# Stacked attention operand: content rows moved next to the rope rows, clearing of the gap removed

## The chip, the cores and the metric

One NeuronCore of a Trainium2 chip runs the whole program. The metric is the device time of one execution in microseconds (us). The profiled execution has a span (first to last instruction) and a time of its own; both are given below beside the median of the timed runs.

## What is computed

A transformer block with adaptive layer norm, for 8 samples of 512 tokens and 256 features, all in float32:

```
mod = (silu(c) @ wmod)            # sa, ca, ga, sb, cb, gb per sample
h = layernorm(x) * (1 + ca) + sa
x = x + ga * attention(h)         # 16 heads of 16, latent q and kv
h = layernorm(x) * (1 + cb) + sb
x = x + gb * ffn(h)               # silu(h W1) * (h W3), Hadamard transform, W2
```

In the attention each head's query and key are a content part of 16 and a rope part of 16 that all heads share, so `scores = (q_c . k_c + q_r . k_r) / sqrt(32)`, then a softmax over 512 keys and the product with the values.

## The kernel before

The program is written by hand for five engines with semaphores between them. `on(engine, body)` runs an attention pipeline: a FIRST body that prepares sample 0, then one body for each sample. A body has 16 steps (4 groups of 4 heads, 4 tiles of 128 queries or keys each). In each step TensorE interleaves four max tiles (L582: scores with the queries on the partitions, of which VectorE takes row maxima at L916) and four score tiles (L590: the same with the keys on the partitions and the maximum subtracted by one more row; ScalarE exponentiates at L714). The max tiles run six steps ahead of the score tiles, so the FIRST body has max tiles in its steps 10 to 15 and no score tile. Between them stand small tasks of the neighbouring samples: transposes (`hT`, L484), projections (`kvrope`, `q`, `k`, `v`, L478), the transpose of the maxima (`maxT`, L541) and the probabilities times values (L504). `body2` then runs the feed-forward part.

**The stacked operand.** Products of float32 values are made from a rounded high part and a low rest, three products for each pair. For the scores they are stacked along the contraction: `stack[g]` is 128 partitions by 4 heads by (query, key) by 512 tokens, 16 KB on each partition. Rows 0 to 47 hold the rope part (three pieces of 16 rows, the same for all heads), copied there by GpSimd in `copy_rope` (L1041) from `rope_rows`, which six small transfers fill (L324, through L316). Rows 64 to 111 hold the content part (three pieces of 16 rows), brought by three 256 KB transfers of `load_stack` (L334, through L316) for each group and sample. Row 112 (`MROW`) holds the negated maxima for the queries (ScalarE's transfer at L747) and ones for the keys. Rows 48 to 63 hold nothing. A max tile contracts rows 0 to 111, a score tile rows 0 to 112. So that the unused rows are zero, `clear_hole` (L1032) sets rows 0 to 63 of each `stack[g]` to zero once: three of these on GpSimd's queue right after the ones of `v_ones` (L987) and ahead of `deviation(0)` (L994, L996: variance plus epsilon to the power -0.5 for sample 0), the fourth in the FIRST body ahead of the first two rope copies, behind a wait for the second half of the modulation, since `stack[3]` shares its memory with `wmod_sb`.

**What stands around them.** VectorE normalises sample 0 (`xn`, L822, four instructions) when `rstd` is there, then evacuates the modulation (L816); TensorE transposes `xn` (L484) after both. GpSimd then makes low parts: of the small weights (L1050), of h (L1012), and the rope (L1073 to L1077), after which SyncE issues the rope transfers and, in its queue order, the loads of stack 0, the ones of stack 3, the loads of stack 1, those of stack 2 once `k1` is split (L941), the gates, the samples 2 to 7 of x (L411) and the loads of stack 3. VectorE's queue in the FIRST body has the guarded gates (L832 to L838), the statistics of sample 1 (L793) and the low parts of `q1` and `k1` (L941), in this order, ahead of the first row maximum.

Of the kernel before, what the change touches and what calls it, by code (L numbers as in the profile page):

```python
# [30 lines left out]
def adaln_block(nc, x_in, first_in, wmod, wq_in, wb_in, w1t, w3t, w2t, trig_in, hada_in, out):  # L31
    f32 = mybir.dt.float32
# [5 lines left out]
    P = 128  # L38
# [3 lines left out]
    HD = trig_in.shape[0] // 4  # L42
# [5 lines left out]
    NG = HEADS // J  # L48
    STEPS = NG * TT
    LEAD = 6  # L50
    PART = 2 * HD
    CONTENT_AT = P // 2
    MROW = CONTENT_AT + 3 * HD
    SCALE = float(1.0 / (2 * HD) ** 0.5)
    EPS = 1e-5
# [12 lines left out]
    sem = lambda name: ctx.enter_context(nc.semaphore(name))  # L68
# [3 lines left out]
    with ctx:  # L72
# [43 lines left out]
        def layer(*tensors):  # L116
# [18 lines left out]


        _, wmod_sb, wq_raw, wb_raw, _, hid_lo = layer(
            ("places_0_to_2", [P, (NG - 1) * J * 2 * S], f32), ("wmod_sb", [P, DT, 6 * D + 2 * D], f32),
            ("wq_raw", [P, 2 * D], f32), ("wb_raw", [P, 4 * D], f32), ("rest_of_probs", [P, 2 * J * S - 6 * D], f32),
# [6 lines left out]
        mod_psum, mod_sb = sem("mod_psum"), sem("mod_sb")  # L146
        wq_psum, w_hi_done, w_lo_done, wq_lo_done = (sem(n) for n in ("wq_psum", "w_hi_done", "w_lo_done", "wq_lo_done"))
        gate_psum, gate_step, gate_sb, gates_sent = (sem(n) for n in ("gate_psum", "gate_step", "gate_sb", "gates_sent"))
        consts, ones_set, holes_clear = sem("consts"), sem("ones_set"), sem("holes_clear")

        stats_done, aggr_done, eps_added, rstd_done = (sem(n) for n in ("stats_done", "aggr_done", "eps_added", "rstd_done"))
        centred, xn_done, mod_copied = sem("centred"), sem("xn_done"), sem("mod_copied")
# [124 lines left out]
        def wait(engine, semaphore, value):  # L277

            if not isinstance(value, int) or value > 0:
                engine.wait_ge(semaphore, value)  # L280
# [22 lines left out]
        def _(sp):  # L303
# [10 lines left out]
            def move(to, source, signals):  # L314

                sp.dma_start(to.bitcast(f32), source.bitcast(f32)).then_inc(signals, 16)  # L316
# [9 lines left out]
            def load_stack(n, g, before):  # L326
# [5 lines left out]
                for part, (one, two) in enumerate(((Q_HI, K_HI), (Q_HI, K_LO), (Q_LO, K_HI))):  # L332
                    to = CONTENT_AT + HD * part
                    move(stack[g][to:to + HD, :, :, :].rearrange("p j a s -> p (j a s)"),  # L334
# [651 lines left out]
        def _(pool):  # L986
# [3 lines left out]
            def deviation(n):  # L990

                wait(pool, aggr_done, TT * (n + 1))
                wait(pool, xn_done, 2 * n)
                nc.gpsimd.tensor_tensor(var_eps[:, :], mean_var[:, :, 1], eps_c[:, :], ALU.add).then_inc(eps_added, 1)  # L994
                wait(pool, eps_added, n + 1)
                nc.gpsimd.tensor_tensor(rstd[:, :], var_eps[:, :], half_c[:, :], ALU.pow).then_inc(rstd_done, 1)  # L996

            def normalise(n, at):

                wait(pool, rstd_done, n + 1)  # L1000
                for i in range(2):
                    tiles = slice(2 * i, 2 * i + 2)
                    nc.gpsimd.tensor_tensor(xn[:, tiles, :], x[:, at, tiles, :],
                                            mean_var[:, tiles, 0:1].to_broadcast([P, 2, D]), ALU.subtract).then_inc(centred, 1)
                    wait(pool, centred, 2 * (n - 1) + (i + 1))
                    nc.gpsimd.tensor_tensor(xn[:, tiles, :], xn[:, tiles, :],
                                            rstd[:, tiles].rearrange("p (t o) -> p t o", o=1).to_broadcast([P, 2, D]), ALU.mult).then_inc(xn_done, 1)

            def h_lo_parts(n):
                for i in range(DT):  # L1010
                    wait(pool, h_hi_done, DT * n + i + 1)
                    nc.gpsimd.tensor_tensor(h_lo[:, i, :], h_raw[:, i, :], h_hi[:, i, :].bitcast(f32), ALU.subtract).then_inc(h_lo_done, 1)  # L1012

            def normalise_attn(n, i):

                wait(pool, inv_loaded, 16 * (DT * n + i + 1))
                nc.gpsimd.tensor_tensor(attn[:, i, :], attn[:, i, :], inv[:, i, :], ALU.mult).then_inc(norm_done, 1)

            def attn_lo_part(n, i):
                wait(pool, attn_hi_done, DT * n + i + 1)  # L1020
                wait(pool, y_gated_done, 2 * n)
                nc.gpsimd.tensor_tensor(attn_lo[:, i, :], attn[:, i, :], attn_hi[:, i, :].bitcast(f32), ALU.subtract).then_inc(attn_lo_done, 1)

            def add_attention(n, i):

                wait(pool, y_gated_done, 2 * n + i + 1)
                here = x[:, n, 2 * i:2 * i + 2, :]
                nc.gpsimd.tensor_tensor(here, here, y_gated[:, 2 * i:2 * i + 2, :], ALU.add).then_inc(x1_done, 1)

            def clear_hole(g):  # L1030

                nc.gpsimd.memset(stack[g][0:CONTENT_AT, :, :, :].bitcast(f32), 0.0).then_inc(holes_clear, 1)  # L1032

            def copy_rope(n, g, before):

                wait(pool, rope_staged, STAGED * (n + 1))
                if before:
                    wait(pool, sc_full, TILES * (n - 1) + J * TT * (g + 1))
                if n == 0:
                    wait(pool, holes_clear, g + 1)  # L1040
                nc.gpsimd.tensor_copy(stack[g][0:3 * HD, :, :, :],  # L1041
                                      rope_rows.bitcast(f32).rearrange("p (o a) s -> p o a s", o=1).to_broadcast([3 * HD, J, 2, S])).then_inc(rope_copied[g], 1)

            for g in range(NG - 1):
                clear_hole(g)
            deviation(0)

            for i, (lo, raw, hi) in enumerate(((wkr_lo, wkr_raw, wkr_hi), (wb_lo, wb_raw[:, :], wb_hi))):
# [3 lines left out]
            def copy_v(n, g, waits):  # L1052

                wait(pool, v_evac, 2 * (n + 1))
                if waits:
                    wait(pool, pv_done, STEPS * (n - 1) + TT * (g + 1))
                new = v_new[:, :, J * HD * g:J * HD * (g + 1)].rearrange("p t (j d) -> p t j d", j=J)
                place = v_ones[:, :, J * g:J * (g + 1), :, :]
                nc.gpsimd.tensor_tensor(place[:, :, :, :, 0], new, place[:, :, :, :, 1], ALU.mult).then_inc(v_ready, 1)

            def body(k):
                if k.cur:
                    copy_v(k.b, NG - 1, k.prev)
                    copy_rope(k.b, NG - 1, k.prev)
                h_lo_parts(k.b + 1)
                if k.prev:
                    attn_lo_part(k.b - 1, 0)
                if k.nxt:

                    wait(pool, rope_staged, STAGED * (k.b + 1))  # L1070
                    wait(pool, rope_mul, 2 * (k.b + 2))
                    turned = rope_c[0:PART, :]
                    nc.gpsimd.tensor_tensor(r_hi[:, :], turned, rope_s[:, :], ALU.add).then_inc(rhi_done, 1)  # L1073
                    wait(pool, rhi_done, k.b + 2)
                    nc.gpsimd.tensor_tensor(turned, turned, rope_s[:, :], ALU.add).then_inc(rope_added, 1)
                    wait(pool, rope_added, k.b + 2)
                    nc.gpsimd.tensor_tensor(r_lo[:, :], turned, r_hi[:, :].bitcast(f32), ALU.subtract).then_inc(rlo_done, 1)  # L1077
                if k.kinds == FIRST:
                    pool.wait_ge(mod_psum, 2)
                    clear_hole(NG - 1)  # L1080
                    for g in range(2):
                        copy_rope(0, g, False)
                    pool.wait_ge(ones_set, 16 * NG)
                if k.prev:
                    normalise_attn(k.b - 1, 1)
                    attn_lo_part(k.b - 1, 1)
                if k.cur and k.nxt:
                    for g in range(2):
                        copy_rope(k.b + 1, g, True)
                if k.nxt:  # L1090
                    deviation(k.b + 2)
                    normalise(k.b + 2, k.normalised[0])
                if k.ffn:
                    for i in range(DT):
                        pool.wait_ge(w3_hi_done, i + 1)
                        nc.gpsimd.tensor_tensor(w3_lo[:, i, :], w3_raw[:, i, :], w3_hi[:, i, :].bitcast(f32), ALU.subtract).then_inc(w3_split, 1)
                if k.prev:
                    for i in range(2):
                        add_attention(k.b - 1, i)
                if k.nxt:  # L1100
                    copy_rope(k.b + 1, 2, k.cur)
                    for g in range(NG - 1):
                        copy_v(k.b + 1, g, k.cur)
                if k.cur:
                    normalise_attn(k.b, 0)
                if k.ffn:
                    attn_lo_part(k.b, 0)

            on(pool, body)


# [72 lines left out]
```

## Time and profile before

| | us |
|---|---|
| median of three timed runs | 860.49 (860.36 to 860.83) |
| profiled execution, its own time | 857.46 |
| span of the profiled execution | 855.7 |
| TensorE busy | 811.5 (95%) |
| weight loads of TensorE busy | 549.2 (64%) |
| VectorE busy | 524.8 (61%) |
| ScalarE busy | 457.0 (53%) |
| GpSimd busy | 406.2 (47%) |

The span has a start-up of some 70 us, the attention bodies to about 570 us and the feed-forward part to the end. In the rows below, a line of the timeline gives the start in us, the length in us, the engine, the line of the kernel, the operation and its tiles, and in brackets how long the engine sat idle before it and what ended that. DVE is VectorE, ACT ScalarE, POOL GpSimd, SPq the queue of SyncE. PEld is a weight load, PE a matmul; both overlap, so the distance between the starts of two matmuls is what one takes.

### The profile page before, as it was taken

To read this page: it belongs to the slowest core of one execution; us is meant where nothing else is said; L and a number is where in the kernel's file an instruction comes from. 1 tells how busy PE (TensorE), PEld (TensorE's weight loads), DVE (VectorE), ACT (ScalarE), POOL (GpSimd) and SP (SyncE) were. 2 spreads that over 40 slices of the span, in tenths; PEclk is the share of its full clock that TensorE was granted. 3 is DMA by queue.
4 is the path that set the end of the run, shared out by engine and by line. 5 is a ranking of instruction groups with operands and counts; after the bars stand their busy time and mean duration, and the time that the engine had idled before them with its cause. 6 is when DMAs were issued, how large, how long until landed. Compare 5 with 4: busy or idle time off the path is not lost.

```text
span 855.7 us, 12423 instructions
## 1 busy us (share of the span) xinstructions
PE 811.5 (95%) x4324; PEld 549.2 (64%) x4324; DVE 524.8 (61%) x923; ACT 457.0 (53%) x853; POOL 406.2 (47%) x306
## 2 busy tenths in 40 slices
PE   2778999999999999999999999999999999999997
PEld 2435555565565565565555554457898988989887
DVE  2476777877867777777777767477334343343332
ACT  1205677767767767767767767664133242242321
POOL 7573555465466366366366474137414234133211
PEclk9957999999999999999999999999999999999999
DMA  5295364464454554544644647200001001001010
GB/s 176 37 157 116 54 98 59 80 83 64 77 78 63 83 72 66 88 66 70 87 62 71 89 58 148 91 20 20 31 1 31 30 1 31 0 31 31 0 32 25
DMA packets 40529, 52.99 MB, mean 62 GB/s; under 512 B 12360, under 2 KB 23880, under 8 KB 40480
## 3 DMA queue, kind: packets, MB, share of 16 engines
q1 hardware_dynamic: 40224, 52.11, 35.6%
q8 instruction: 27, 0.44, 0.3%
q10 hardware_dynamic: 256, 0.26, 0.2%
q14 instruction: 22, 0.18, 0.1%
HBM read 16.39 MB, written 4.47 MB: 24 GB/s over the span
## 4 chain that ended last, share of the span: by engine, by line
PE 80%; DMA 7%; ACT 6%; DVE 3%; POOL 2%; issue 2%; SPq 0%; ACTq 0%; POOLq 0%; DVEq 0%
PE ps L478 30%; PE ps L590 13%; PE ps L504 12%; PE ps L582 11%; PE ps L650 11%; DMA stack<-neg_max 6%; ACT probs L714 3%; PE ps L484 1%; POOL stack L1032 1%; PE ps L541 1%; ACT h_hi L673 1%; DMA w_raw<-w2t 1%; ACT h_raw L668 1%; ACT neg_max L745 1%; ACT pv_sb L678 1%
## 5 line engine op out<-in xcount | busy, mean ns | idle before, releaser
L916 DVE TENSOR_REDUCE maxima<-ps 128x1 f32<-128x512 f32 x512 | 320.0, 682 | 101.6 <-PE ps L582 99.4
L714 ACT ACTIVATE probs<-ps 128x512 f32<-128x512 f32 x512 | 273.0, 608 | 122.0 <-PE ps L590 121.8
L590 PE MATMUL ps<-stack 113*128 113x512 f32 x512 | 217.4, 428 | 9.9 <-DMA stack<-neg_max 8.6
L582 PE MATMUL ps<-stack 112*128 112x512 f32 x512 | 208.9, 415 | 1.3 <-DVE maxima L916 1.3
L590 PEld LDWEIGHTS ps<-stack 113*128 113x128 f32 x512 | 96.7, 190 | 142.1 <-ACT probs L714 68.4
L504 PE MATMUL ps<-probs,v_ones 128*32 128x512 f32 x1024 | 136.4, 605 | 0.0
L764 ACT ACTIVATE silu_sb<-ps 128x512 f32<-128x512 f32 x64 | 38.3, 598 | 164.0 <-PE ps L478 164.0
L1041 POOL CAST stack<-rope_rows 48x4096 fp32r<-48x4096 f32 x32 | 115.7, 3619 | 13.2 <-DMA rope_rows<-r_hi 9.6
L582 PEld LDWEIGHTS ps<-stack 112*128 112x128 f32 x512 | 99.9, 196 | 24.2 <-DVE maxima L916 7.4
L957 DVE TENSOR_TENSOR hid<-ps,silu_sb 128x512 f32<-128x512 f32 x64 | 44.2, 690 | 93.3 <-PE ps L478 86.7
L1012 POOL TENSOR_TENSOR h_lo<-h_raw,h_hi 128x512 fp32r<-128x512 f32 x32 | 40.9, 1288 | 95.7 <-ACT h_hi L673 95.4
L478 PE MATMUL ps<-h_hi,w_hi 128*128 128x512 f32 x256 | 80.8, 397 | 0.0
L478 PE MATMUL ps<-h_hi,w_lo 128*128 128x512 f32 x256 | 80.4, 395 | 0.0
L478 PE MATMUL ps<-h_lo,w_hi 128*128 128x512 f32 x256 | 80.2, 394 | 0.0
L650 PE MATMUL ps<-w_hi,hid_hi 128*128 128x256 f32 x256 | 72.5, 283 | 2.1 <-DVE hid_lo L960 2.1
L650 PE MATMUL ps<-w_lo,hid_hi 128*128 128x256 f32 x256 | 72.4, 283 | 0.0
L650 PE MATMUL ps<-w_hi,hid_lo 128*128 128x256 f32 x256 | 72.4, 283 | 0.0
L1132 POOL TENSOR_TENSOR x<-x,h_raw 128x256 f32 (+1 forms) x32 | 22.6, 739 | 79.0 <-DVE h_raw L982 79.0
L478 PEld LDWEIGHTS ps<-h_lo,w_hi 128*128 128x128 f32 x256 | 48.3, 188 | 11.3
L478 PEld LDWEIGHTS ps<-h_hi,w_lo 128*128 128x128 f32 x256 | 48.2, 188 | 11.2
L982 DVE TENSOR_TENSOR h_raw<-ps,gate_now 128x256 f32<-128x256 f32 x32 | 11.5, 419 | 70.8 <-PE ps L650 70.8
L478 PEld LDWEIGHTS ps<-h_hi,w_hi 128*128 128x128 f32 x256 | 47.2, 189 | 10.7 <-issue 0.8
(109 smaller groups left out, 1028.5 us busy)
## 6 DMA issues: line engine op xcount, KB each, us to landing
stack<-parts SPq DMA_DIRECT2D x96, 256.0 KB, 7.5
x<-x_in SPq DMA_DIRECT2D x8, 512.0 KB, 10.7
attn<-pv_sb SPq DMA_DIRECT2D x32, 128.0 KB
inv<-inv_dram SPq DMA_DIRECT2D x16, 256.0 KB
out<-x SPq DMA_DIRECT2D x7, 512.0 KB, 3.1
gate_now<-gates_dram SPq DMA_DIRECT2D x16, 128.0 KB, 4.3
wmod_sb<-wmod SPq DMA_DIRECT2D x1, 1024.0 KB, 10.0
rope_rows<-r_hi SPq DMA_DIRECT2D x32, 32.0 KB, 2.0
```

The source lines that it names most:

```text
L478: last = nc.tensor.matmul(dst, a, b, start=start and i == 0, stop=i == n_terms - 1)
L504: last = nc.tensor.matmul(ps[2 * HD * j:2 * HD * (j + 1), PVB, :], v_ones[:, pt, J * pg + j, :, :].rearrange("p d o -> p (d o)"), probs[:, ...
L582: nc.tensor.matmul(ps[:, MAXB + max_turn[at], :], stack[mg][0:MROW, j, 0, qt * P:(qt + 1) * P], stack[mg][0:MROW, j, 1, :], start=True, st ...
L590: nc.tensor.matmul(ps[:, SCB + sc_turn[at], :], stack[g][0:MROW + 1, j, 1, kt * P:(kt + 1) * P], stack[g][0:MROW + 1, j, 0, :], start=True ...
L650: last = nc.tensor.matmul(ps[:, OB + t, 0:D], h[:, m, rows], w[:, m, :], start=m == 0 and i == 0, stop=m == HT - 1 and i == 2)
L714: nc.scalar.activation(probs[:, s % 2, j, :], ps[:, SCB + sc_turn[J * s + j], :], ACT.Exp, scale=SCALE).then_inc(exp_done, 1)
L764: nc.scalar.activation(silu_sb[:, m % 2, :], ps[:, GB + m % 2, :], ACT.Silu).then_inc(silu_done, 1)
L916: nc.vector.tensor_reduce(out=maxima[mg % 2][:, qt, j:j + 1], in_=ps[:, MAXB + max_turn[at], :], axis=AX.X, op=ALU.max).then_inc(max_free, 1)
L957: nc.vector.tensor_tensor(hid[:, m % 2, :], ps[:, UB + m % 2, :], silu_sb[:, m % 2, :], ALU.mult).then_inc(hid_done, 1)
L1012: nc.gpsimd.tensor_tensor(h_lo[:, i, :], h_raw[:, i, :], h_hi[:, i, :].bitcast(f32), ALU.subtract).then_inc(h_lo_done, 1)
L1041: nc.gpsimd.tensor_copy(stack[g][0:3 * HD, :, :, :], rope_rows.bitcast(f32).rearrange("p (o a) s -> p o a s", o=1).to_broadcast([3 * HD, J ...
L1132: nc.gpsimd.tensor_tensor(here, here, y_gated[:, t, :], ALU.add).then_inc(res_done, 1)
```

## The change

Content rows start at row 48 in place of 64, so the stacked operand has rows 0 to 47 (rope), 48 to 95 (content) and 96 (maxima and ones). No row is unused, and the clearing, its semaphore and the two waits that belonged to it are gone. A max tile contracts 96 rows and a score tile 97. Everything else, the number of transfers and their sizes too, is as before.

```diff
-    CONTENT_AT = P // 2
+    CONTENT_AT = 3 * HD
     MROW = CONTENT_AT + 3 * HD
@@
-        consts, ones_set, holes_clear = sem("consts"), sem("ones_set"), sem("holes_clear")
+        consts, ones_set = sem("consts"), sem("ones_set")
@@
-            def clear_hole(g):
-
-                nc.gpsimd.memset(stack[g][0:CONTENT_AT, :, :, :].bitcast(f32), 0.0).then_inc(holes_clear, 1)
-
             def copy_rope(n, g, before):
 
                 wait(pool, rope_staged, STAGED * (n + 1))
                 if before:
                     wait(pool, sc_full, TILES * (n - 1) + J * TT * (g + 1))
-                if n == 0:
-                    wait(pool, holes_clear, g + 1)
@@
-            for g in range(NG - 1):
-                clear_hole(g)
             deviation(0)
@@
                 if k.kinds == FIRST:
-                    pool.wait_ge(mod_psum, 2)
-                    clear_hole(NG - 1)
                     for g in range(2):
                         copy_rope(0, g, False)
```

## Rows read from the trace of the kernel before

**Rows 1.** Windows: length, busy (count) per engine, granted clock, DMA share, GB/s

```profile
200.00:260.00 60.00, 59.51 (x317) 34.73 (x318) 45.38 (x79) 41.37 (x80) 33.37 (x25) 1.00 0.52 76
70.00:73.00 3.00, 3.00 (x9) 2.51 (x10) 1.38 (x2) 1.20 (x2) 0.00 (x0) 0.50 1.06 110
```

**Rows 2.** Timeline of the first 20 us, all engines

```profile
2.59 10.41 POOL L1032 MEMSET stack<- 64x4096 f32 x3
...
6.93 0.38 DVE L802 BATCH_NORM_AGGREGATE mean_var<-stats 128x2 f32<-128x6 f32 x4
...
7.86 3.55 PE L443 MATMUL ps<-silu_ct,wmod_sb 128*128 128x8 f32 x16 [7.86 <-DMA wmod_sb<-wmod]
10.52 1.04 ACT L664 CAST wb_hi<-wb_raw 128x1024 fp32r<-128x1024 f32 x1 [6.72 <-DMA wb_raw<-wb_in]
13.05 0.20 POOL L994 TENSOR_TENSOR var_eps<-mean_var,eps_c 128x4 f32<-128x4 f32 x1
...
14.32 0.73 POOL L1050 TENSOR_TENSOR wkr_lo<-first,wkr_hi 128x256 fp32r<-128x256 f32 x1
14.39 3.80 DVE L822 TENSOR_SCALAR xn<-x,mean_var,rstd 128x256 f32<-128x256 f32 x4 [7.08 <-POOL rstd L996]
15.01 2.39 POOL L1050 TENSOR_TENSOR wb_lo<-wb_raw,wb_hi 128x1024 fp32r<-128x1024 f32 x1
...
18.41 1.12 PE L484 MATMUL ps<-first,xn 128*128 128x128 f32 x4 [7.00 <-DVE mod_t L816]
```

**Rows 3.** Timeline of VectorE, the second and the last of the four xn instructions

```profile
15.12 2.42 DVE L822 TENSOR_SCALAR xn<-x,mean_var,rstd 128x256 f32<-128x256 f32 x1
...
17.79 0.40 DVE L822 TENSOR_SCALAR xn<-x,mean_var,rstd 128x256 f32<-128x256 f32 x1
```

**Rows 4.** Timeline of 37 to 50 us: fourth clearing, gates, k1, first maxima

```profile
37.20 3.51 POOL L1032 MEMSET stack<- 64x4096 f32 x1 [3.66 <-PE ps L443]
...
38.05 2.93 DVE L834 TENSOR_SCALAR inv<-inv 8x512 f32<-8x512 f32 x1
...
40.65 3.78 POOL L1041 CAST stack<-rope_rows 48x4096 fp32r<-48x4096 f32 x1
...
41.73 3.25 DVE L838 SCALAR_TENSOR_TENSOR inv<-inv 8x512 f32<-8x512 f32 x1
...
46.93 0.80 PE L478 MATMUL ps<-kv,wb_hi 128*128 128x512 f32 x1 [5.37 <-DVE parts L941]
...
49.71 3.07 DVE L916 TENSOR_REDUCE maxima<-ps 128x1 f32<-128x512 f32 x5
```

**Rows 5.** Transfers issued 36.73 and 38.7: KB each, us to landing

```profile
rope_rows<-r_hi SPq DMA_DIRECT2D x1, 32.0 KB, 1.9
...
stack<-parts SPq DMA_DIRECT2D x1, 256.0 KB, 8.1
```

**Rows 6.** Chain of waits at 64 us, and the first score tile in the timeline

```profile
64.02 5.89 DMA stack<-neg_max
...
69.94 0.80 PE L590 MATMUL ps<-stack 113*128 113x512 f32 x1 [3.32 <-DMA stack<-neg_max]
```

**Rows 7.** Timeline of TensorE: matmuls of 64 and 128 rows, and of 112 and 113

```profile
247.63 0.38 PE L478 MATMUL ps<-wb_hi,kv 128*128 128x256 f32 x1
...
247.94 0.38 PE L478 MATMUL ps<-wb_lo,kv 64*128 64x256 f32 x1
...
250.06 0.40 PE L582 MATMUL ps<-stack 112*128 112x512 f32 x1
250.30 0.40 PE L590 MATMUL ps<-stack 113*128 113x512 f32 x1
```

**Rows 8.** Groups by shape, 70 to 513 us: busy us, mean ns, idle before

```profile
L582 PEld LDWEIGHTS ps<-stack 112*128 112x128 f32 x451 | 86.0, 191 | 14.9 <-DVE maxima L916 0.6
...
L478 PEld LDWEIGHTS ps<-wb_lo,kv 64*128 64x128 f32 x28 | 5.1, 183 | 5.3 <-issue 3.5
```

**Rows 9.** Waits of TensorE over the span: us in total, times, longest

```profile
PE ps L590 <- DMA stack<-neg_max: 8.6, 8, 3.3
```

## The prediction

> **What bounds the kernel now.** I read the windows first. In the attention bodies TensorE is busy 59.51 of 60 us while GpSimd has 33 and VectorE 45 [rows 1], so there a GpSimd instruction less is worth nothing, and only what a max or score tile costs TensorE counts. The start-up is the opposite: TensorE waits there for a chain of small steps. So I read its timeline in order of time and asked of each wait what ended it.
>
> First stretch, to 18.4 us: the statistics of sample 0 are complete at 6.93 + 0.38 = 7.31 us, but GpSimd is inside three clearings from 2.59 to 13.0 us, and the two tiny instructions that make `rstd` start at 13.05. TensorE's first transposes start at 18.41, after 7.00 us of idleness [rows 2]. Second stretch, 37 to 50 us: the gates on VectorE take 2.93 and 3.25 us for 8 by 512 values, and the matmul of `k1` waits 5.37 us behind them [rows 4]. After it come the max tiles, the first transfer of maxima and, at 69.94, the first score tile [rows 6]. From there everything follows at TensorE's pace.
>
> **Part 1: three clearings ahead of `deviation(0)` go.** They are 10.41 us of GpSimd [rows 2], of which not all is path. `var_eps` can start at about 7.35 in place of 13.05, gain 5.7. From its start to the start of `xn` are 14.39 - 13.05 = 1.34 us (`xn` follows `rstd`), so `xn` starts at 8.7. What is late next? Before, `xn` took 3.80 us in four instructions: the last took 0.40, but the second (from 15.12) took 2.42 and ended at 17.54, just after `wb_lo` on GpSimd ended at 15.01 + 2.39 = 17.40, and the first ended as the second began, just after `wkr_lo` ended at 15.05 [rows 2, 3]. So VectorE stood still while GpSimd had these. Now `wkr_lo` still follows `rstd` (0.73 us, to 9.4), but `wb_lo` needs the cast `wb_hi` that ends at 10.52 + 1.04 = 11.56, so it runs from 11.6 to 14.0, after `xn`. The other three take about 0.35 each, and `xn` is done at 9.4 + 1.1 = 10.5. Then the modulation is late: its 16 matmuls wait for their weights' transfer and end at 7.86 + 3.55 = 11.41; two small VectorE instructions (0.24 us) follow, and the transposes start at about 11.7. **Term 1: 18.41 - 11.7 = 6.7 us**, not 10.4. If VectorE and GpSimd do not part as I think, it is 5.7, the shift of `rstd` alone. From the transposes on the steps to 37 us (h, its low part, rope, `q0`) wait for each other and for no transfer, so they shift as a block; `wb_lo` is out of GpSimd's way at 14.0, while the first low part of h is asked for at about 11.7 + 2.6 = 14.3 (a transpose of 1.1 us and two ScalarE instructions ahead of it).
>
> The Trainium skill ("SBUF — State Buffer", section "SBUF: two separate sides") has a rule on this: VectorE, in some of its modes, and GpSimd share a port pair that one of them holds for a whole instruction while the other blocks fully. The two xn instructions that end just after GpSimd's agree with it. Were the long xn instructions slow for a reason of their own, the shift would be 5.7 and not 6.7.
>
> **Part 2: the fourth clearing goes.** From here I use the old times; all are 6.7 us earlier in the new kernel. The clearing held GpSimd from 37.20 to 40.71, and L834, started at 38.05, ended at 40.98; L838 started at 41.73 and ended at 44.98, when the first rope copy had ended at 44.43 and the second had just begun [rows 4]. So L834 needs about 0.3 us by itself. Without the clearing it ends near 38.4, and L836 (0.7 us) near 39.1. The rope copy then starts when its rows have landed: the last of six small transfers was issued at 36.73 and took 1.9 us [rows 5], so 38.65, and it is 3.78 us long, to 42.4. L838 now starts just behind it and is held until 42.4; it ends near 42.9 in place of 44.98. The statistics and the low part of `q1` keep their 1.95 us (44.98 to 46.93), so `k1` starts at 44.9: 2.0 earlier. If L838 is not held, `k1` could start at 43, limited by `q1` itself. But stack 0 has to be there too: its third load, issued at about 38.7, took 8.1 us [rows 5] and landed at 46.8, and its issue is bound to the rope transfers, which shift by term 1 and no more. From the start of `k1` to the first row maximum are 49.71 - 46.93 = 2.8 us (its matmuls, its two halves, the low one ahead of the maximum in VectorE's queue); from 44.9 that gives 47.7. A tile that starts at 46.8 is ready at 47.6, so the load just doesn't decide. The first maximum moves from 49.71 to about 47.8. **Term 2: 1.9 us** at this point.
>
> **Part 3: from the maxima to the first score tile.** The sequence of row maxima is unchanged, so the transfer of the first negated maxima is issued 1.9 us earlier, at 62.1. It took 5.89 us and landed as the x loads before it drained (the samples 2 to 7 are in the same engines) [rows 6]. If its length stays, all of 1.9 us survives. If it lands only when the x loads are through, it depends on them: their issue also moves with `k1`, but the stack loads ahead of them fill the engines without a gap, and I estimate 1.4 us from the one gap of the loads of stack 2. If nothing of it moves, term 2 is zero. I take 1.7, between 1.4 and 1.9.
>
> **Part 4: the rows of the tiles.** 1,024 tiles have 96 or 97 rows in place of 112 or 113. The tiles come 0.24 us apart for 512 columns [rows 7], and a weight load of 112 rows takes 191 ns, one of 64 rows 183 [rows 8]. Time goes by columns here: I take 0, with bounds of -1 us (1 ns for each tile) and +1 us. TensorE's activity is the same in the new form, and I take the clock to behave alike.
>
> **Part 5: transfers.** The content loads keep their size and their 16 partitions each; I take 0. The score tiles wait for the maxima 8.6 us in all, 3.3 of it at the first [rows 9], so loads that are quicker by enough would give at most the 5.3 us of the other seven waits, and slower ones cost about as much; I keep both outside the forecast, the first as rival (b).
>
> **Part 6: the clock.** At 70 to 73 us, behind the wait that ends at 69.94, TensorE is still granted half (1.2 GHz); in the bodies it is granted all of 2.4 GHz [rows 1, 6]. Each microsecond by which the rise comes later or earlier costs or gives some 0.5 us, since 512 columns take 512 / 1.2 GHz = 0.43 us in place of 0.24. Where it falls in the shifted kernel can't be read from this trace; I take 0 and keep +-2 us (also for an earlier rise in the first 40 us, where gaps between matmuls become shorter).
>
> **Sum.** 6.7 + 1.7 = 8.4 us. Against the profiled execution: 857.46 - 8.4 = 849.1 (span 847.3). The median of the runs is 3.03 us above that execution, so the forecast for the median is 860.49 - 8.4 = 852.1. The clearings add up to 13.9 us; 5.5 us of that lies beside other waits.
>
> **Rivals.**
> (a) **The array is cut differently.** Here time is lost. The trace shows what a change between two row sizes costs: the matmuls of `v`, 128 rows then 64 rows, come 0.31 us apart though they have 256 columns, while 512 columns of alternating 112 and 113 rows come 0.24 apart, and 256 would be 0.12 [rows 7]. If 96 rows (three strips of 32) counted as a size of its own and 97 rows as the full array, every tile would pay between 0.31 - 0.24 = 0.07 us and 0.31 - 0.12 = 0.19 us, times 1,024 tiles: 72 to 195 us, 924 to 1,047 us in all; I name 985. It decides from 97 against 96 rows, in every step of every body. Against it: 112, 113 and 128 rows alternate now without cost, and nothing is smaller than 65 rows. The Trainium skill ("TensorEngine Tiling (Array Packing)", sections "Available Configurations" and "Key Properties") says that changing the mode drains the engine, and lists row sizes of 128, 64 and 32 only. By that list 96 rows stay in the full mode and nothing is lost. Chance 5%.
> (b) **Transfers overlap better.** The content pieces go to rows 48, 64 and 80 in place of 64, 80 and 96. If the first and the third shared a way into the memory before and don't now, the loads ahead of each transfer of maxima finish sooner and the seven waits of 5.3 us go: 852.1 - 5.3 = 846.8. For it: 256 KB each 2.4 us apart is 110 GB/s, with the transfer engines busy all the time (share 1.06) [rows 1], so something limits them. Against: the three go one after the other, so they hardly meet. The Trainium skill ("SBUF — State Buffer", Door 1: The DMA port swizzle) has such a rule: rows below 64 and from 64 on lie on different ports, and rows 32 apart within a half share one, so the pieces at 64 and 96 shared their ports and those at 48, 64 and 80 don't. Chance 7%.
> (c) **The gain stops at the first score tile.** The maxima land with the end of the x loads, or the start is held by something else, and only 5.7 to 6.7 us stay: 853.8 to 854.8. It lies inside the range, and its 18% are counted with the forecast's.
> (d) **The clearing covered other waits entirely**, so that less than 1.7 us is left: 860. Against it: TensorE's 7.00 us of idleness are ended by the chain that they head. Chance 3%.
>
> **How the numbers follow.** Forecast 65% and (c) 18%, together 83%; (b) 7%, (a) 5%, (d) 3%; 2% for slower loads or weaker clock that cost more than the gain. The range reaches from the forecast less an early clock (852.1 - 2 - 1 = 849.1) to 5.7 us of gain with a late clock (854.8 + 1.5 = 856.3); it leaves out (b), (a) and (d). About 0.2% (1.7 us) is what a measurement can tell from no change. Faster by more: 90%. Within: 3%. Slower: 7%.
>
> **What the new profile would show.** `var_eps` at 7.4 us, `xn` with a total of 1.8 us, transposes at 11.7; L834 at 0.3 us; the first score tile at 69.94 - 8.4 = 61.5 us; tiles 0.24 us apart as before and weight loads of 190 ns; waits for the maxima as before. A first score tile earlier than 60.5 or later than 64, or a distance other than 0.24, would show a step wrong; so would a TensorE that turns fast much later than 3.5 us after that tile.

## The result, and the profile after

| | before | changed |
|---|---|---|
| median of nine runs, us | 860.71 (858.3 to 863.46) | 851.88 (848.71 to 856.98) |
| ratio, 95% interval | | 0.9905 (0.9878 to 0.9931) |
| profiled execution, us (span) | 857.46 (855.7) | 848.71 (846.9) |
| GpSimd busy, us | 406.2 | 391.9 |
| TensorE busy, us | 811.5 | 811.4 |

The changed kernel is 8.8 us faster by the medians (5.9 to 10.5 by the interval); the forecast was 8.4 us (852.1, range 849.1 to 856.3). GpSimd is relieved of 14.3 us, and TensorE's work is the same to 0.1 us.

The timeline of the first 20 us of the changed kernel, all engines, against [rows 2, 3]:

```profile
6.40 0.38 DVE L802 BATCH_NORM_AGGREGATE mean_var<-stats 128x2 f32<-128x6 f32 x4
6.93 0.20 POOL L994 TENSOR_TENSOR var_eps<-mean_var,eps_c 128x4 f32<-128x4 f32 x1 [4.38 <-DVE mean_var L802]
...
7.91 3.56 PE L443 MATMUL ps<-silu_ct,wmod_sb 128*128 128x8 f32 x16 [7.91 <-DMA wmod_sb<-wmod]
...
8.27 1.78 DVE L822 TENSOR_SCALAR xn<-x,mean_var,rstd 128x256 f32<-128x256 f32 x4 [1.49 <-POOL rstd L996]
...
11.60 2.34 POOL L1042 TENSOR_TENSOR wb_lo<-wb_raw,wb_hi 128x1024 fp32r<-128x1024 f32 x1 [2.66 <-ACT wb_hi L664]
11.81 1.11 PE L484 MATMUL ps<-first,xn 128*128 128x128 f32 x4 [0.35 <-DVE mod_t L816]
...
18.40 0.63 PE L478 MATMUL ps<-h_hi,wkr_lo 128*128 128x512 f32 x2
18.86 0.63 PE L478 MATMUL ps<-h_lo,wkr_hi 128*128 128x512 f32 x2
```

`var_eps` waits for the statistics now and no longer for a clearing, `xn` takes 1.78 us in place of 3.80 because `wb_lo` comes after it, and the transposes start at 11.81, right behind the modulation's matmuls. The last two rows bring something new: two matmuls of 512 columns in 0.46 us, the pace that TensorE has in the bodies at its full level of 2.4 GHz. Before, the same two took 0.86 us, the pace of 1.2 GHz (timeline of TensorE of the kernel before):

```profile
25.45 1.05 PE L478 MATMUL ps<-h_hi,wkr_lo 128*128 128x512 f32 x2
26.31 1.05 PE L478 MATMUL ps<-h_lo,wkr_hi 128*128 128x512 f32 x2
```

The granted clock reads 1.00 in both stretches.

The timeline of 28 to 40 us, against [rows 4]:

```profile
28.91 0.41 DVE L834 TENSOR_SCALAR inv<-inv 8x512 f32<-8x512 f32 x1
...
30.08 0.68 DVE L838 SCALAR_TENSOR_TENSOR inv<-inv 8x512 f32<-8x512 f32 x1
...
30.89 7.13 POOL L1035 CAST stack<-rope_rows 48x4096 fp32r<-48x4096 f32 x2 [5.20 <-DMA rope_rows<-r_hi]
...
33.39 0.79 PE L478 MATMUL ps<-kv,wb_hi 128*128 128x512 f32 x1 [1.40 <-DVE parts L941]
...
38.94 4.17 PE L582 MATMUL ps<-stack 96*128 96x512 f32 x7 [4.04 <-DMA stack<-parts]
...
39.78 3.08 DVE L916 TENSOR_REDUCE maxima<-ps 128x1 f32<-128x512 f32 x5 [3.52 <-PE ps L582]
```

The gates take 0.41 and 0.68 us in place of 2.93 and 3.25. `k1` waits 1.40 us in place of 5.37. But the bracket of the first max tile names what is late next: 4.04 us of waiting for the content loads of stack 0.

The waits of TensorE over the span, against [rows 9], with the new one:

```profile
PE ps L443 <- DMA wmod_sb<-wmod: 7.9, 1, 7.9
PE ps L590 <- DMA stack<-neg_max: 7.1, 9, 3.1
PE ps L582 <- DMA stack<-parts: 4.0, 1, 4.0
```

The chain of waits and the first score tile, against [rows 6]; then windows of the clock's rise and of a body, against [rows 1] (columns as there), and two tiles of a body, against [rows 7]:

```profile
54.08 5.62 DMA stack<-neg_max
```

```profile
59.74 0.79 PE L590 MATMUL ps<-stack 97*128 97x512 f32 x1 [3.05 <-DMA stack<-neg_max]
```

```profile
61.00:64.00 3.00, 3.00 (x10) 2.41 (x10) 1.82 (x3) 1.92 (x4) 0.00 (x0) 0.50 1.10 135
65.00:67.00 2.00, 2.00 (x16) 0.86 (x14) 1.39 (x3) 1.86 (x4) 1.28 (x1) 1.00 0.86 96
190.00:250.00 60.00, 59.62 (x323) 34.44 (x322) 45.98 (x81) 41.98 (x82) 34.05 (x24) 1.00 0.53 78
```

```profile
299.91 0.40 PE L582 MATMUL ps<-stack 96*128 96x512 f32 x1
300.15 0.39 PE L590 MATMUL ps<-stack 97*128 97x512 f32 x1
```

The first score tile comes at 59.74 in place of 69.94, 10.2 us earlier. Not all of it reaches the end. The full clock comes about 5.2 us behind that tile in place of some 3.6, and at the first group of probabilities times values (65.97 in place of 75.47) 9.5 us are left. At the first matmul of the output product of the feed-forward part (588.30 in place of 597.06) it is 8.8; part of that is a new wait of 0.43 us at 579.41 for a low part on GpSimd. The tiles themselves are 0.24 us apart as before.

### The profile page after: what moved, and what is told of

The parts are those of the page before. It is cut to its first block, busy times and chain, and to the rows that moved or that the text cites. A ratio compares the mean times of both kernels' runs of the same rounds, so it can differ in the third digit from the quotient of the medians.

```text
span 846.9 us, 12416 instructions
## 1 busy us (share of the span) xinstructions
PE 811.4 (96%) x4324; PEld 548.2 (65%) x4324; DVE 516.5 (61%) x923; ACT 456.8 (54%) x853; POOL 391.9 (46%) x302
## 4 chain that ended last, share of the span: by engine, by line
PE 79%; DMA 8%; ACT 6%; DVE 2%; POOL 2%; issue 1%; SPq 1%; ACTq 0%; POOLq 0%; DVEq 0%
PE ps L478 27%; PE ps L590 14%; PE ps L504 12%; PE ps L582 11%; PE ps L650 11%; DMA stack<-neg_max 6%; ACT probs L714 3%; PE ps L484 1%; PE ps L541 1%; DMA stack<-parts 1%; ACT h_hi L673 1%; DMA wmod_sb<-wmod 1%; ACT neg_max L745 1%; DVE maxima L916 1%; ACT h_raw L668 1%
## 5 line engine op out<-in xcount | busy, mean ns | idle before, releaser
L590 PE MATMUL ps<-stack 97*128 97x512 f32 x512 | 217.8, 429 | 8.2 <-DMA stack<-neg_max 7.1
L582 PE MATMUL ps<-stack 96*128 96x512 f32 x512 | 209.9, 417 | 5.1 <-DMA stack<-parts 4.0
L590 PEld LDWEIGHTS ps<-stack 97*128 97x128 f32 x512 | 97.2, 191 | 140.4 <-ACT probs L714 65.5
L582 PEld LDWEIGHTS ps<-stack 96*128 96x128 f32 x512 | 100.4, 197 | 29.7 <-DVE maxima L916 8.6
L478 PE MATMUL ps<-h_hi,w_hi 128*128 128x512 f32 x256 | 80.8, 397 | 0.0
L478 PE MATMUL ps<-h_hi,w_lo 128*128 128x512 f32 x256 | 80.4, 395 | 0.0
L478 PE MATMUL ps<-h_lo,w_hi 128*128 128x512 f32 x256 | 80.2, 394 | 0.0
L478 PEld LDWEIGHTS ps<-h_lo,w_hi 128*128 128x128 f32 x256 | 48.3, 189 | 11.4
L478 PEld LDWEIGHTS ps<-h_hi,w_lo 128*128 128x128 f32 x256 | 48.3, 188 | 11.2
L478 PEld LDWEIGHTS ps<-h_hi,w_hi 128*128 128x128 f32 x256 | 47.2, 189 | 10.7 <-issue 0.8
```

The source lines that it names most:

```text
L478: last = nc.tensor.matmul(dst, a, b, start=start and i == 0, stop=i == n_terms - 1)
L582: nc.tensor.matmul(ps[:, MAXB + max_turn[at], :], stack[mg][0:MROW, j, 0, qt * P:(qt + 1) * P], stack[mg][0:MROW, j, 1, :], start=True, st ...
L590: nc.tensor.matmul(ps[:, SCB + sc_turn[at], :], stack[g][0:MROW + 1, j, 1, kt * P:(kt + 1) * P], stack[g][0:MROW + 1, j, 0, :], start=True ...
```

## The experiments

The first question was what the rows give and what each clearing takes. Four kernels ran together on one chip, with the kernel before at 860.91 us.

**e1: the new rows, all clearings kept.** The edit to the changed kernel (`clear_rows` is `clear_hole` for rows 0 to 47, with its semaphore and the waits put back):

```diff
+            for g in range(NG - 1):
+                clear_rows(g)
             deviation(0)
...
                 if k.kinds == FIRST:
+                    pool.wait_ge(mod_psum, 2)
+                    clear_rows(NG - 1)
```

> The new rows (content at 48, maxima at 96) with all four clearings and their waits put back; they now set rows 0 to 47 and take the same time, since it goes by the 4,096 elements of a partition. If the whole gain comes from the clearings: ratio 1.000 (0.998 to 1.002) to the kernel before, transposes at 18.4 us, first score tile at 69.9. If the 96 rows or the other landing places of the transfers give something (the rival with 7%): waits for the maxima shorter by several us and a ratio of 0.994 to 0.997.

860.93 us, ratio 0.9991 (0.9962 to 1.002). The rows give nothing that can be measured, which here means less than some 3 us. The transposes are at 18.40 us again. But the first score tile came at 74.5 us, not at 69.9, in a profiled execution of 861.6 us of span: the start of one and the same work can be some us longer. That needed an explanation.

**e2: only the three clearings ahead of the deviation kept** (the first two added lines of e1).

> The changed kernel with only the three clearings ahead of the first deviation put back. Theory: the first stretch returns (transposes at 18.4 us), the second keeps its gain, in which the gates take 0.4 and 0.7 us and the first max tile then waits for the third load of stack 0, so about 2.0 us of gain are left: ratio 0.9975 to the kernel before, first score tile at 67.9. Rival, that the clock of TensorE in the start made the second gain: it would be gone too, ratio 1.000.

860.06 us, ratio 0.9988 (0.9954 to 1.0022), first score tile at 73.65. The interval holds the 0.9975 of the theory and the 1.000 of its rival, so the time decides nothing. The profiled execution shows that the step itself failed there: L834 was expected at 0.4 us and the tile at 67.9 (timeline of e2):

```profile
38.73 7.33 POOL L1040 CAST stack<-rope_rows 48x4096 fp32r<-48x4096 f32 x2 [5.19 <-DMA rope_rows<-r_hi]
...
39.62 2.99 DVE L834 TENSOR_SCALAR inv<-inv 8x512 f32<-8x512 f32 x1
...
43.35 3.25 DVE L838 SCALAR_TENSOR_TENSOR inv<-inv 8x512 f32<-8x512 f32 x1
```

The rope copy takes GpSimd just before L834 and holds VectorE as the clearing did. In the changed kernel's profile the gates were through 0.1 us ahead of the copy. Which comes first depends on how fast TensorE had been until then.

**e3: only the fourth clearing kept** (the last two added lines of e1).

> The changed kernel with only the fourth clearing put back (ahead of the first rope copies). Theory: transposes at 11.8 us as in the changed kernel, L834 held to the end of the clearing (about 2.9 us), the first row maximum about 2 us later than in the changed kernel: first score tile at 61.8 and a gain of 6.6 to 7.5 us, ratio 0.992. Rival, that only the third load of stack 0 decides (it lands at 38.9 us either way): no loss, ratio 0.990, first score tile at 59.8.

854.94 us, ratio 0.992 (0.989 to 0.9949), which holds the 0.992 of the theory and the 0.990 of its rival. L834 took 2.93 us, as the theory has it; the first score tile came at 67.19, later than both had said.

**e4: the changed kernel again.**

> The changed kernel unaltered, as the reference on the same chip for the other three, and for where TensorE's clock rises: the same program, so the first score tile at 59.7 us. If the clock's rise is a matter of chance, it stands at another place than 64.9 us here and the span moves by about half of that difference; if it follows the program, it stands there again.

850.71 us, ratio 0.9914 (0.9879 to 0.9949); first score tile at 60.78 us, clock back at about 65.8, 5 us behind it as before. Up to 18 us, e3 and e4 issue the same work, but not at the same pace (timelines of TensorE, e3 and then e4):

```profile
19.31 1.05 PE L478 MATMUL ps<-h_hi,wkr_lo 128*128 128x512 f32 x2
20.16 1.05 PE L478 MATMUL ps<-h_lo,wkr_hi 128*128 128x512 f32 x2
```

```profile
19.46 0.62 PE L478 MATMUL ps<-h_hi,wkr_lo 128*128 128x512 f32 x2
19.92 0.63 PE L478 MATMUL ps<-h_lo,wkr_hi 128*128 128x512 f32 x2
```

Two matmuls in 0.85 us in e3 and in 0.46 us in e4: TensorE runs at 1.2 GHz in one and at 2.4 in the other. From the first transposes to the first matmul of `k0` (L478, kv) it is 17.5 us in e3 and 13.4 in e4 and in the changed kernel. The runs of e4 lay between 847.85 and 860.23 us, those of the kernel before between 854.93 and 863.93. The mean granted clock of each run goes with its time: in e2 the two shortest of twelve runs (854.05 and 854.71 us) had 0.978, the two longest (863.77 and 865.9) 0.972 and 0.969. The new theory: the spread is the clock in the start.

**e5 and e6: the waits of the start filled.** The edit, in e5 (the changed kernel) and with other counts in e6 (the kernel before: 30 more behind the first modulation, 22 ahead of step 9 and none ahead of step 10):

```diff
+        busy = sb("busy", [P, 112], f32r)
...
+            def keep_busy(count):
+                for _ in range(count):
+                    nc.tensor.matmul(ps[0:112, SCB + 2, 0:448], busy[:, :],
+                        busy[:, :].rearrange("p (o s) -> p o s", o=1).to_broadcast([P, 4, 112]), start=True, stop=True)
+            keep_busy(18)
             pe.wait_ge(silu_c, 1)
...
+                    if k.kinds == FIRST:
+                        keep_busy({1: 4, 3: 5, 4: 11, 8: 3, 9: 6, 10: 18}.get(s, 0))
...
+                        if k.kinds == SECOND and s == 0 and j == 0:
+                            keep_busy(14)
```

> The changed kernel with extra matmuls of 448 columns on a small constant tile, results unread, put into the waits of TensorE in the start: 18 before the first modulation, 4, 5, 11, 3, 6 and 18 ahead of steps 1, 3, 4, 8, 9 and 10 of the FIRST body, 14 ahead of the first score tile. Theory: the spread of runs over some 10 us comes from where TensorE's clock rises in the first 75 us. Kept busy it is at the full level from about 10 us and again behind the first score tile, so the runs lie within 4 us and at or below the lowest of the changed kernel (847.9): ratio 0.983 to 0.986. Rival, that the spread has another cause (transfers): the same spread, ratio 0.991 or worse by the extra work.

> The kernel before with the same kind of extra matmuls (18, then 30 behind the first modulation, 4, 5, 11, 3 and 22 ahead of steps 1, 3, 4, 8 and 9, 14 ahead of the first score tile). It gives what the change is worth at an equal clock. Theory: the runs lie within 4 us around 854 to 856, and e5 is 7 to 8 us below (6.7 of the first stretch, the rest of the second). Rival, that the change's gain is mostly an earlier rise of the clock: e5 and e6 within 5 us of each other.

e5: 848.12 us (846.44 to 849.47), ratio 0.9865 (0.9832 to 0.9898). e6: 855.73 us (853.87 to 858.71), ratio 0.9955 (0.9931 to 0.9979). The six runs of e5 and the twelve of e6 lie within 3.0 and 4.8 us, in place of 12.4 (e4, twelve runs) and 10.0 (the kernel before on the same chip, 23 runs), and the kernel before got 4.0 us faster (859.76 beside e6) by work that computes nothing. For the changed kernel the intervals of e5 and e4 overlap, and e5 missed its 0.983 to 0.986 narrowly, as e6 missed its 4 us. In both profiles TensorE has the full level before the first score tile (timeline and window of e6, with the granted clock 1.00 in the third column from the end; e5 has it from 59.1 us, the tile is at 60.10), while in the kernel before, the changed kernel and e4 it comes only behind that tile:

```profile
66.24 0.51 PE L603 MATMUL ps<-stack 113*128 113x512 f32 x1 [0.45 <-DMA stack<-neg_max]
```

```profile
66.00:66.50 0.50, 0.26 (x1) 0.26 (x2) 0.00 (x0) 0.00 (x0) 0.00 (x0) 1.00 1.09 348
```

So a large part of the spread is the clock. It is steadier and not steady: the granted clock is 0.50 from 43 to 59 us in e5 and from 52 to 61 us in e6. The medians of e5 and e6 differ by 7.6 us: that is the change at a steadier clock, as the theory had it (7 to 8), and its rival (under 5) falls.

**e7: rope transfers from ScalarE's queue**, to bring the loads of stack 0 forward:

```diff
-                    stage_rope(k.b + 1)
+                    if k.kinds != FIRST:
+                        stage_rope(k.b + 1)
...
+                            if k.kinds == FIRST and s == 5:
+                                act.wait_ge(rlo_done, 1)   # then the same six transfers by nc.scalar.dma_start
```

> The changed kernel, with the six rope transfers of sample 0 issued from ScalarE's queue (behind its cast for k0) in place of SyncE's, so that the loads of stack 0 are issued 2.0 us earlier, at 27.5 in place of 29.5 us. Theory: the first max tile waits only for the third of these loads, so it starts at 36.9 in place of 38.9 us and the first score tile at 57.7 in place of 59.7 (with the clock as in the profiled changed kernel); ratio to before 0.989, 2.0 us below the changed kernel. Rival, that the first transfer of maxima ends with the x loads: the first max tile earlier, the first score tile no earlier than 58.8.

Both the theory and its rival missed: 860.25 us, ratio 0.9997 (0.9969 to 1.0026). The timeline of e7:

```profile
28.73 2.24 SPq L316 DMA_DIRECT2D stack<-parts  x3
...
30.96 2.04 ACTq L712 DMA_DIRECT2D rope_rows<-r_hi  x1
...
39.45 7.13 POOL L1042 CAST stack<-rope_rows 48x4096 fp32r<-48x4096 f32 x2 [12.52 <-DMA rope_rows<-r_hi]
...
43.18 4.14 PE L583 MATMUL ps<-stack 96*128 96x512 f32 x7 [3.66 <-POOL stack L1042]
```

The small rope transfer that is alone takes 1.9 us [rows 5]. Issued behind the big loads of another queue it was there after 8.4 us, and the first max tile waited for the rope copy instead. Here a second queue did not get past the first one's backlog. ScalarE's issues also held `v0` back (its copy starts at 33.04 in place of 29.19).

**e8: the low parts of the small weights after xn**, in the kernel before:

```diff
                 pool.wait_ge(w_hi_done, i + 1)
+                pool.wait_ge(xn_done, 2)
```

> The kernel before, with GpSimd's two low parts of the small weights held back until xn is done. Theory (VectorE's xn instructions were held by these two): xn takes 1.4 to 1.8 us in place of 3.80 and the first transposes start at 16.2 us in place of 18.4. Rival (the xn instructions are slow by themselves): 3.8 us, 18.4.

The timeline of e8:

```profile
14.39 1.38 DVE L822 TENSOR_SCALAR xn<-x,mean_var,rstd 128x256 f32<-128x256 f32 x4 [7.59 <-POOL rstd L996]
...
15.99 1.11 PE L484 MATMUL ps<-first,xn 128*128 128x128 f32 x4 [3.94 <-DVE mod_t L816]
```

`xn` takes 1.38 us and the transposes start 2.4 us earlier: VectorE had been held by GpSimd's two instructions. The one time taken, 860.39 us (span 858.6), does not show it; it is a single run, and the first score tile was at 69.92, where it had been. The first transfer of maxima was issued 1.2 us earlier (62.86) and took that much longer. The profiles in which the first score tile waits for this transfer show a pattern. The x loads move data at about 350 GB/s; when that rate ends tells when they are through:

| | issued before the x loads are through, us | first score tile after the issue, us |
|---|---|---|
| changed, e4, e6 | 6.9, 6.8, 6.9 | 5.7, 5.6, 5.6 |
| before | 5.0 | 5.9 |
| e8 | 4.6 | 7.1 |
| e3, e1, e2 | 4.0, 4.0, 3.9 | 7.7, 9.0, 8.0 |
| e7 | 2.7 | 10.1 |

The loads of stack 3 are issued right behind the x loads, so this table cannot tell the two apart.

**e9: the x loads, and with them the loads of stack 3 behind them in the queue, after the first transfer of maxima**, in the changed kernel:

```diff
+                    sp.wait_ge(max_loaded, 16)
                     for b in range(2, B):
                         sp.dma_start(x[:, b, :, :], ...
```

> The changed kernel, with SyncE's loads of the samples 2 to 7 of x held back until the first transfer of maxima has landed. In the runs so far that transfer took 5.6 us when issued 6.8 us before these loads were through, and 7.1 to 10.1 when issued 4.6 to 2.7 us before. Theory: the x loads and the loads of stack 3 behind them are what it waits for. Without them it takes 2 to 3 us, the first score tile waits less than 0.5 us and starts at 56.7 us (2.5 to 3 us earlier), and slow starts no longer lose more: ratio 0.986 to the kernel before. Rival (it is slow by itself, a few large packets to one partition): 5.6 us as before, no gain.

The timeline of e9, where SyncE's wait shows the landing:

```profile
53.83 1.19 ACTq L748 DMA_DIRECT2D stack<-neg_max  x1
55.85 4.44 SPq L412 DMA_DIRECT2D x<-x_in  x6
56.23 0.63 PE L591 MATMUL ps<-stack 97*128 97x512 f32 x1
```

The transfer takes 2.0 us and the first score tile has no wait at all and starts 3.5 us earlier (0.3 of it from an earlier start). 848.59 us (845.66 to 853.75), ratio 0.9887 (0.985 to 0.9925): the mechanism is as expected, but the interval holds the 0.986 of the theory and the changed kernel's 0.9905, so a gain in time is not shown. In this execution the waits for later maxima were 6.0 us in place of 4.0, and 1.8 us went to the load of a feed-forward weight, so part of it was given back.

**e10: e5 and e9 together**, without the 14 matmuls ahead of the first score tile.

> e9 with the extra matmuls of e5, less the 14 ahead of the first score tile. Theory: both gains add, since one is the clock of the start and the other a transfer: 848.1 - 3 = 845 us, ratio 0.983, runs within 4 us. Rival: without the wait ahead of the first score tile nothing is left for the clock to gain, and the ratio stays at 0.9865.

846.39 us (844.78 to 849.77), ratio 0.9858 (0.9825 to 0.9891). It has the lowest median of all, 5.5 us below the changed kernel, which was timed in another group of runs. The ratio lies nearer to the 0.9865 of the rival than to the 0.983 of the theory, and its interval and that of e5 overlap: whether the two gains add is not settled.

**e11: e6 with the new rows**, that is e1 at a steadier clock.

> e6 (the kernel before with extra matmuls) with the new rows and all four clearings kept, so that it differs from e6 by the rows alone, at a steadier clock. Theory: 855.7 us as e6, within 1.5 us. Rival (the rows or the landing places are worth something by themselves): 851 to 853 us.

855.78 us (853.24 to 859.72) against 855.73 of e6. The rows and the landing places are worth nothing that shows, now to some 2 us. The twelve runs spread over 6.5 us, more than those of e6.

**e12: e11 without the fourth clearing.**

> e11 without the fourth clearing: the three clearings ahead of the first deviation kept, the new rows, the extra matmuls of e6. It prices the fourth clearing at a steadier clock, where e2 could not. Theory: with TensorE fast the gates come just ahead of the first rope copy and take 0.4 and 0.7 us; the first max tile then waits for the third load of stack 0, at 44.8 us in place of 45.3, the first row maximum comes 1.2 us earlier: 854.5 us. Rival (as in e2): the rope copy takes the place of the clearing, L834 takes 2.9 us again, and the time stays at 855.7.

852.6 us (852.36 to 855.4), ratio 0.991 (0.9882 to 0.9939). The timeline of e12:

```profile
34.75 0.42 DVE L850 TENSOR_SCALAR inv<-inv 8x512 f32<-8x512 f32 x1
...
35.92 0.68 DVE L854 SCALAR_TENSOR_TENSOR inv<-inv 8x512 f32<-8x512 f32 x1
...
36.73 7.14 POOL L1056 CAST stack<-rope_rows 48x4096 fp32r<-48x4096 f32 x2 [5.20 <-DMA rope_rows<-r_hi]
...
44.79 0.96 PE L593 MATMUL ps<-stack 96*128 96x512 f32 x3 [0.94 <-DMA stack<-parts]
45.33 3.08 DVE L932 TENSOR_REDUCE maxima<-ps 128x1 f32<-128x512 f32 x5
```

The gates are short, the first max tile starts at 44.79 as expected and waits for the load, and the first maximum comes 1.26 us earlier than in e6 (45.33 against 46.59) and 0.55 earlier than in e11 (45.88), from which e12 differs by the one clearing. The median is 3.1 us below e6 where 1.2 were expected; the rest is not explained by this stretch.

By the medians, then, the fourth clearing cost 3.1 us and the three others 4.5 (e12 less e5), each with some 3 us of uncertainty: e12 ran on another chip, where the kernel before was 2.0 us slower (861.79 against 859.76). The profiles give another split. From e12 to e5 the first row maximum moves by 6.42 us (45.33 to 38.91), from e6 to e12 by 1.26; together they are the 7.7 us that the medians of e5 and e6 also give (7.6). So the sum is shown, and how it divides between the two stretches is not settled by the times.

## Why the prediction was right, step by step

**Part 1** held. Forecast 18.41 to 11.7, measured 11.81: 6.6 us for 6.7. The statistics set the start, `xn` was no longer held, and the modulation was late next. (The statistics ended at 6.78 in this execution and not at 7.31, which changed nothing, since the modulation was later.) That VectorE had been held by GpSimd is shown by e8, where GpSimd's two instructions are moved away and `xn` falls from 3.80 to 1.38 us, and by L834, which takes 0.41 us in the changed kernel and 2.93 with the fourth clearing put back (e3). The rule of the Trainium skill ("SBUF — State Buffer", section "SBUF: two separate sides"), a port pair that one of the two engines holds for a whole instruction, agrees with these numbers.

**"They shift as a block"**, said of the steps from the transposes to 37 us, failed. The rope's first instruction (L927) came 7.86 us earlier (19.54 for 27.40), 1.26 more than the transposes, because TensorE was fast in this execution and slow in the one before. Part 6 had kept +-2 us for the clock and taken 0; it named the gaps of the first 40 us, but did not ask which level the kernel before had there. It was the half level, at 25 us at least. The granted clock does not tell, as it says 1.00 in both kernels; the distance of two matmuls does.

**Part 2** came to the right sum by a step that failed. L838 was forecast to be held by the rope copy; it was not, since the gates came ahead of it, and `k1` started 3.7 us earlier than forecast (33.39 + 7.86 = 41.25 in the old times, for 44.9). So the load decided, which the prediction had put just behind `k1`: the third load of stack 0 was forecast to land at 46.8, and the first max tile, waiting for it, started at 38.94 + 7.86 = 46.80. First maximum: 49.71 - (39.78 + 7.86) = 2.1 us for the 1.9 of term 2. With TensorE at the half level in the start L838 was held (e2), and at the full level it was not (the changed kernel, e12).

**Part 3**: 1.7 was taken; from the issue of the transfer to the first score tile it was 5.66 us for 5.92, so all of term 2 survived and 0.3 us more. That the loads behind it in the engines delay it was right (e9: 2.0 us without the x loads and those of stack 3), that it might end only with the x loads was not: it landed before they were through.

**Parts 4 and 5**: 0 and 0, and nothing was measured (e1 to some 3 us, e11 to some 2). Rival (a) fell: tiles of 96 and 97 rows are 0.24 us apart, so no cost comes from alternating them. The list of row sizes in the Trainium skill ("TensorEngine Tiling (Array Packing)", section "Available Configurations") agrees. Rival (b) fell: the waits behind the first were 4.0 us for 5.3 in this profile, but e11, where only the rows and landing places differ, moved the median by 0.05 us against e6. Whether the port map of the Trainium skill ("SBUF — State Buffer", section "Door 1: The DMA port swizzle") holds for these loads no run here shows, since they are issued one after another.

**Part 6** did cost something: the rise came 5.2 us behind the first score tile for some 3.6, and 0.7 us were lost. With the first score tile at 59.74 (the prediction's own signs called anything before 60.5 a step gone wrong), and a full clock that came 5.2 us behind it where 3.5 was expected, two of those signs were there. The step that failed is the clock: its level in the start and the place of its rise.

**The sum**, by the two profiles: 6.6 + 1.26 + 2.07 + 0.27 - 0.7 (clock) - 0.7 (start of the feed-forward part) = 8.8 us. The forecast of 8.4 met it because what it left out, a start at the full level and the later losses, nearly cancelled: that the sum came so close is luck. At a steadier clock the change is worth 7.6 us.

## What to carry to other kernels

An instruction that sets memory to zero at the head of a queue costs as much as what stands behind it waits, and more where its engine holds another: go from the first wait of the slowest engine back to it, and name what is late next (here the transfer of the modulation's weights, then a 256 KB load) before you count its length as gain. In a start-up with waits, compare kernels with the waits filled or with many runs, and read the clock from the distance of equal matmuls, not from the column alone. Look for a small transfer on which everything waits and for large loads ahead of it or beside it that nobody needs yet: holding them back brought the transfer from 5.7 to 2.0 us (e9), though a gain in the whole time was not shown, and issuing the small one from another queue made it later (e7).

## What was not expected of the hardware

- The same work in the start differed by 4.1 us between executions (17.5 us in e3, 13.4 in e4), with TensorE at the pace of 1.2 GHz in one and of 2.4 in the other. The granted clock says 1.00 in both until its first change (33 us in e3, 32 in e4). After the first score tile the full level came 3.4 to 6.4 us later in the profiles without extra matmuls.
- Matmuls whose results nobody reads made the kernel before 4 us faster (0.9955, 0.9931 to 0.9979). For the changed kernel the median fell by 2.6 to 3.8 us (848.12 in e5 against 850.71 in e4 and 851.88), but on another chip and with overlapping intervals.
- An 8 KB transfer took 2.0 us alone and up to 10.1 us to the matmul that waited for it behind large loads of another queue, and the rope's 32 KB took 8.4 us in place of 1.9.
